# Routing of a mixture of experts woven into the output products, and combine weights applied after the experts

**Profiler page.** How to read it: one execution, slowest core, us unless ns; L and a number is a source line. 1 busy time by engine, 2 the same in 40 slices (tenths; PEclk the granted TensorE clock), 3 DMA queues, 4 the chain that set the end, 5 groups by cost and what they waited for, 6 DMA issues and landing times.

```text
span 443.8 us, 9604 instructions
## 1 busy us (share of the span) xinstructions
PE 374.6 (84%) x2974; PEld 289.1 (65%) x2975; DVE 251.3 (57%) x845; ACT 165.8 (37%) x325; POOL 160.6 (36%) x181
## 2 busy tenths in 40 slices
PE   1568576899958895939999999999999999999656
PEld 1466342444437843716989889898899889999522
DVE  3302221210069537587878778777687777875744
ACT  1211110201233402602556556565565555656400
POOL 1523150000000002003675656665675655665310
PEclk9988996899976597978999999999999999999959
DMA  7999863999360000101799999998998995224896
GB/s 267 322 335 361 307 212 128 375 418 401 73 257 31 3 0 31 66 0 49 230 315 313 339 323 312 330 310 313 305 324 301 317 294 176 74 86 127 262 383 241
DMA packets 34016, 103.29 MB, mean 233 GB/s; under 512 B 8318, under 2 KB 8550, under 8 KB 33450
## 3 DMA queue, kind: packets, MB, share of 16 engines
q1 hardware_dynamic: 21002, 77.41, 50.1%
q0 software_dynamic: 12960, 25.20, 17.0%
HBM read 97.56 MB, written 17.01 MB: 258 GB/s over the span
## 4 chain that ended last, share of the span: by engine, by line
PE 33%; DMA 10%; issue 5%; DVE 4%; POOL 3%; ACT 1%; POOLq 0%; DVEq 0%; ACTq 0%
PE bank L1121 19%; DMA gathered<-tokens,idx 7%; PE bank L1128 6%; PE bank L1100 4%; PE bank L1074 2%; DMA places<-rows 2%; POOL rows L1090 1%; DMA rows<-eo,idx 1%; PE bank L1374 1%; POOL gathered L1085 1%; DVE pick L1068 1%; PE bank L1379 1%; DVE dn_lo L1296 1%; DVE hid L1286 0%; DVE hid_hi L1289 0%
## 5 line engine op out<-in xcount | busy, mean ns | idle before, releaser
L1121 PE MATMUL bank<-slotT,places 128*128 128x112 f32 x1008 | 127.2, 279 | 0.9 <-DVE hid_lo L1291 0.5
L1121 PEld LDWEIGHTS bank<-slotT,places 128*128 128x128 f32 x1008 | 117.5, 192 | 2.1 <-DVE hid_lo L1291 0.7
L1085 POOL DMA_INDIRECT gathered<-tokens,idx x65 | 64.8, 997 | 88.1 <-DVE idx L1081 83.4
L1090 POOL DMA_INDIRECT rows<-eo,idx x65 | 69.3, 1066 | 27.5 <-issue 23.7
L1068 DVE TENSOR_SCALAR pick<-slot_no,jtab,gpos 128x112 bf16<-128x112 bf16 x260 | 62.3, 311 | 0.4 <-PEq L787 0.3
L1344 ACT ACTIVATE eo<-bank,wslot 112x512 f32<-112x512 f32 x65 | 44.7, 688 | 27.9 <-PE bank L1128 27.9
L1286 DVE TENSOR_TENSOR hid<-sil,bank 128x112 f32<-128x112 f32 x65 | 17.6, 271 | 47.2 <-ACT sil L1339 47.2
L1296 DVE TENSOR_TENSOR dn_lo<-places,dn_hi 128x512 fp32r<-128x512 f32 x63 | 43.6, 692 | 0.0
L1350 ACT ACTIVATE slotT<-bank 128x448 f32<-128x448 f32 x65 | 34.9, 537 | 18.9 <-PE bank L1100 18.6
L1339 ACT ACTIVATE sil<-bank 128x112 f32<-128x112 f32 x65 | 17.1, 264 | 60.6 <-PE bank L1121 60.6
L1334 ACT ACTIVATE dn_hi<-places 128x512 fp32r<-128x512 f32 x63 | 39.7, 629 | 0.0
(11 more groups left out here) (190 smaller groups left out, 499.1 us busy)
## 6 DMA issues: line engine op xcount, KB each, us to landing
places<-in_w_expert SPq DMA_DIRECT2D x63, 768.0 KB, 7.6
places<-rows SPq DMA_DIRECT2D x7, 1024.0 KB, 8.0
cbuf<-in_ctx_both SPq DMA_DIRECT2D x16, 256.0 KB, 6.0
cbuf<-in_ctx_both POOLq DMA_DIRECT2D x16, 256.0 KB, 6.1
places<-in_ctx_both SPq DMA_DIRECT2D x16, 256.0 KB, 6.4
places<-in_ctx_both POOLq DMA_DIRECT2D x16, 256.0 KB, 6.0
places<-in_w_qkv SPq DMA_DIRECT2D x2, 1536.0 KB, 7.7
last<-in_w_expert SPq DMA_DIRECT2D x2, 768.0 KB, 21.8
```

The costliest lines, as they stand in the source:

```text
L1085: return nc.gpsimd.indirect_dma_start(gathered[0:slots, b], None, tokens, bass.IndirectOffsetOnAxis(ap=idx[0:slots, u, 0:1], axis=0), boun ...
L1090: return nc.gpsimd.indirect_dma_start(rows, bass.IndirectOffsetOnAxis(ap=idx[0:slots, u, 1:2], axis=0), eo[0:slots, b], None, bounds_check ...
L1121: ins = nc.tensor.matmul(bank[:, 2 + b, half * SL:(half + 1) * SL], gate_w(w, half, k), slotT[:, b, k], start=(k == 0), stop=(k == KD - 1))
```

**Starting point.**

| | us |
|---|---|
| median of 3 runs (range) | 449.43 (443.36 to 454.06) |
| the profiled execution's own time | 445.74 |
| its span | 443.8 |
| PE busy in the span | 374.6 (84%) |
| DVE busy | 251.3 (57%) |
| ACT busy | 165.8 (37%) |
| POOL busy | 160.6 (36%) |
| choice of experts for all tiles (chosen_b, L856) written | 184.9 |
| the eight shared down product records (L1374) | 5.7, mean 855 ns |
| the four adds of the shared expert (L1262) | 3.0 |
| the turns and router products, 174.6 to 182.4 | 3.8 and 4.4 busy |

**Computes.**

```python
h = layernorm(x)                                   # (512, 512)
shared = silu(h @ shared_gate.T) * (h @ shared_up.T) @ shared_down.T
shared = sigmoid(h @ shared_expert_gate.T) * shared
probs = softmax(h @ router.T)                      # 64 experts
top_vals, top_idx = top_k(probs, 8)
top_vals /= top_vals.sum(-1)                       # combine weights
out = sum over the 8 chosen experts e of  top_vals[e] * (silu(g) * u) @ down[e].T,  g, u = split(h @ gate_up[e].T)
x = x + out + shared
```

**Change tried.** After each tile's output product its norm, turn, router product and choice follow, interleaved with the products of the next tiles. The constants are made during attention, the block between choice and experts is gone, and the normalized tokens are stored tile by tile. A token's place is counted per expert instead of over all slots, so that a pick compares the places of one expert with 1 to 112 in one instruction. The info table has three columns instead of six. The overflow counts are made between the first picks, and the shared expert's gate and up products are spread between them, its down products come after the last item. Combine weights are computed in parts during items 4 to 13 and applied when ranks are read back: by TensorE with diagonal matrices of the weights for ranks 1, 3, 5 and 7, and by VectorE as scaled adds for ranks 0, 2, 4 and 6. GpSimd has a loop of its own.

```diff
+
+                    def norm_ffn(j):
+
                         vec.wait_ge(y_done, j + 1)
                         nc.vector.tensor_tensor(xt[:, j], bank[:, 4 + j], xt[:, j], ALU.add).then_inc(x2_ready, 1)
                         vec.wait_ge(x2_ready, j + 1)
                         norm_stats(j)
+                        vec.wait_ge(ln_step, FFN + 4 * j + 1)
+                        nc.vector.bn_aggr(mv[:, j], stats[:, j]).then_inc(ln_step, 1)
+                        vec.wait_ge(ln_step, FFN + 4 * j + 2)
+                        nc.vector.tensor_scalar(var[:, j:j + 1], mv[:, j, 1:2], EPS, None, ALU.add).then_inc(ln_step, 1)
+                        vec.wait_ge(std_ready, 2 + j + 1)
+                        nc.vector.reciprocal(rstd[:, j:j + 1], std[:, j:j + 1]).then_inc(ln_step, 1)
+                        vec.wait_ge(ln_step, FFN + 4 * j + 4)
+                        nc.vector.tensor_scalar(xn[:, j], xt[:, j], mv[:, j, 0:1], rstd[:, j:j + 1],
+                                                ALU.subtract, ALU.mult).then_inc(xn_ready, 1)
+
+                    def choose(j):
+
+                        logits_j = bank[:, 4 + j, 0:E]
+                        vec.wait_ge(logit_done, j + 1)
+                        nc.vector.max(top8[:, j], logits_j).then_inc(step, 1)
+                        vec.wait_ge(step, 2 * j + 1)
+                        nc.vector.tensor_scalar(nl[:, j:j + 1], top8[:, j, 0:1], -1.0, None, ALU.mult).then_inc(nl_ready, 1)
+                        nc.vector.match_replace(rest[:, j % 2], top8[:, j], logits_j, -3.0e38).then_inc(step, 1)
+                        vec.wait_ge(step, 2 * j + 2)
+                        if j >= 2:
+                            vec.wait_ge(chosen_ready, j - 1)
+                        nc.vector.tensor_tensor(chosen_b[:, j], rest[:, j % 2], logits_j, ALU.not_equal
+                                                ).then_inc(chosen_ready, 1)
+
+                    norm_ffn(0)
+                    norm_ffn(1)
+                    norm_ffn(2)
+                    choose(0)
+                    norm_ffn(3)
+                    choose(1)
+                    choose(2)
+                    choose(3)
...
+
+                    def project(j):
                         pe.wait_ge(oT_ready, j + 1)
                         for k in range(KD):
                             ins = nc.tensor.matmul(bank[:, 4 + j], oT[:, k, j * P:(j + 1) * P], wout_sb[:, k],
                                                    start=(k == 0), stop=(k == KD - 1))
                         ins.then_inc(y_done, 1)
 
+                    def turn_ffn(j):
+                        pe.wait_ge(xn_ready, 2 * NT + j + 1)
+                        pe.wait_ge(oT_ready, j % 2 + 1)
+                        if j >= 2:
+                            pe.wait_ge(xT_ready, 2 * NT + j - 1)
+                        for k in range(KD):
+                            ins = nc.tensor.transpose(bank[:, j % 2, k * P:(k + 1) * P],
+                                                      xn[:, j, k * P:(k + 1) * P], ident[:])
+                        ins.then_inc(xT_done, 1)
+
+                    def router(j):
+                        pe.wait_ge(x2_ready, j + 1)
+                        pe.wait_ge(xT_ready, 2 * NT + j + 1)
+                        for k in range(KD):
+                            ins = nc.tensor.matmul(bank[:, 4 + j, 0:EO], xT[:, k, j * P:(j + 1) * P],
+                                                   wr_sb[:, k], start=(k == 0), stop=(k == KD - 1))
+                        ins.then_inc(logit_done, 1)
+
+                    project(0)
+                    project(1)
+                    turn_ffn(0)
+                    project(2)
+                    turn_ffn(1)
+                    router(0)
+                    project(3)
+                    turn_ffn(2)
+                    router(1)
+                    turn_ffn(3)
+                    router(2)
+                    router(3)
...
-                    chain(nc.vector.tensor_copy(info[:, :, :, 3], comb[:]))
-                    chain(nc.vector.tensor_tensor(left[:, 0], comb[:], info[:, :, :, 3], ALU.subtract))
-                    chain(nc.vector.tensor_copy(info[:, :, :, 4], left[:, 0]))
-                    chain(nc.vector.tensor_tensor(left[:, 1], left[:, 0], info[:, :, :, 4], ALU.subtract))
-                    nc.vector.tensor_copy(info[:, :, :, 5], left[:, 1]).then_inc(cast, 1)
-
...
-                return one(E if e is None else e)
-
-            def pick_slots(b, jcol, col):
-
+            def pick_slots(b, col):
+
+                return nc.vector.tensor_tensor(pick[:, b], slot1[:].unsqueeze(1).broadcast_to([P, NT, SL]),
+                                               posp[:, :, col].broadcast_to([P, NT, SL]), ALU.is_equal)
+
+            def pick_over(b, o, col):
+
+                return nc.vector.scalar_tensor_tensor(
+                    out=pick[:, b], in0=slot1[:].unsqueeze(1).broadcast_to([P, NT, SL]), scalar=over_slot[:, o],
+                    in1=posp[:, :, col].broadcast_to([P, NT, SL]), op0=ALU.add, op1=ALU.is_equal)
+
+            def index_products(b, col, at):
                 for t in range(NT):
-                    ins = nc.vector.tensor_scalar(pick[:, b, t], slot_no[:, 0:SL], jcol, gpos[:, t, col],
-                                                  ALU.add, ALU.is_equal)
-                return ins
-
-            def index_products(b, col):
-                for t in range(NT):
-                    ins = nc.tensor.matmul(bank[0:SL, 7, 0:NCOL], pick[:, b, t], info[:, t, col].rearrange("p a c -> p (a c)"),
+                    ins = nc.tensor.matmul(bank[0:SL, 7, at:at + NCOL], pick[:, b, t],
+                                           info[:, t, col].rearrange("p a c -> p (a c)"),
                                            start=(t == 0), stop=(t == NT - 1))
                 return ins
 
-            def slot_numbers(u, done):
-
-                nc.vector.tensor_reduce(wslot[:, u:u + 1], bank[0:SL, 7, 3:NCOL], AX_X, ALU.add).then_inc(done, 1)
-                nc.vector.tensor_scalar(idx[:, u], bank[0:SL, 7, 1:3], bank[0:SL, 7, 0:1], float(NONE),
-                                        ALU.add, ALU.add).then_inc(done, 1)
+            def slot_numbers(u, at, done):
+
+                return nc.vector.tensor_scalar(idx[:, u], bank[0:SL, 7, at + 1:at + 3], bank[0:SL, 7, at:at + 1],
+                                               float(NONE), ALU.add, ALU.add).then_inc(done, 1)
...
-            PE_RANKS = (3, 5, 7)
-            DVE_RANKS = (0, 1, 2, 4, 6)
+            PE_RANKS = (1, 3, 5, 7)
+            DVE_RANKS = (0, 2, 4, 6)
+            diag = xT[:].rearrange("p k (t q) -> p (k t) q", q=P)
+            FRONT = 3
+            OV_U, OV_G, OV_AT = GROUP - 1, GB - 1, 2 * NCOL
             SUM_BANK = (0, 1, 6, 7)
...
+                    for n in range(FRONT):
+                        gather_item(n, n % GROUP)
                     overflow_items(pool, ov_step)
-
-                    def step(q, m):
-                        if exists(q, m + 5):
-                            n, u = item(q, m + 5), (m + 5) % GROUP
-                            pool.wait_ge(idx_ready, n * 2 + 2)
-                            at_least(pool, sT_done, n - GB + 1)
-                            move(gather, u % GB, u, ld_g[u % GB])
-                        if exists(q, m - 1):
-                            n, u = item(q, m - 1), (m - 1) % GROUP
-                            pool.wait_ge(eo_ready, n + 1)
-                            move(scatter, u % EB, u, st_e[u % EB])
-
-                    groups(pool, step, 6)
+                    for n in range(FRONT, AHEAD):
+                        gather_item(n, n % GROUP)
+                    for n in range(HEAD):
+                        gather_item(n + AHEAD, (n + AHEAD) % GROUP)
+                        scatter_item(n, n % GROUP)
+                    with pool.Fori(0, TURNS) as q:
+                        for m in range(GROUP):
+                            gather_item(q * GROUP + (HEAD + m + AHEAD), (HEAD + m + AHEAD) % GROUP)
+                            scatter_item(q * GROUP + (HEAD + m), (HEAD + m) % GROUP)
+                    for n in range(PIPED - AHEAD, PIPED):
+                        scatter_item(n, n % GROUP)
...
+                    def positions():
+                        vec.wait_ge(route_done, PLACES)
+                        nc.vector.scalar_tensor_tensor(
+                            out=posp[:], in0=bank[:, 0, 0:NT * E].rearrange("p (t e) -> p t e", t=NT), scalar=1.0,
+                            in1=chosen_b[:], op0=ALU.add, op1=ALU.mult).then_inc(route_step, 1)
+                        vec.wait_ge(route_step, 1)
...
+                        elif i <= TOP:
+                            k, done = i - 1, NT + 1 + 2 * (i - 1)
+                            vec.wait_ge(w_step, done)
+                            nc.vector.scalar_tensor_tensor(out=part_w[:], in0=ranks[:], scalar=float(k), in1=lexp[:],
```

(146 more changed lines are left out.)

411 lines of the change are left out of this document (153 added, 258 removed).

**Effect.** New time over old: 0.954, so faster.

The changed kernel takes 425.64 us in the median of four runs (423.4 to 428.5). The kernel before, now with four runs, stands at 446.77 us (443.36 to 454.06). The ratio is 0.954, interval 0.947 to 0.962: faster by about 21 us. The profiled execution took 427.36 us.

What follows compares the result with a forecast made beforehand. TensorE was taken to bound the kernel from the first expert product on; bringing that product from 207.4 to about 194 us saves 13.5 us, with 0 us at the end. 449.4 - 13.5 gives 436 us, range 428 to 444.

Steps and rivals of the forecast that it cites:

- the place: Before the loop: first expert product at about 194 us, 13.5 us earlier, passing through the loop undiminished; 0 us at the end.
- The way to the other side: Before the loop and at the end: overflow counts and 15 us of VectorE work eat the gain and more; then 452 us.
- the waits up to the last choice: Before the last choice: one wait near the first normalization, one near the last; last choice at 182 us against 184.9 before.
- The first term: Start of the sum to the last choice: 9.7 us of output products on TensorE, first at 159.8 us.
- from choice to first pick: Between last choice and first pick: two short product groups, a position step and a copy, some 3 us instead of 11.2.
- from first pick to first expert product: Before the loop: first pick at 185 us, first expert product at about 194 us, shared gate-up products filling TensorE.
- nothing for the loop: Expert loop: TensorE bounds it, so lighter VectorE picks and dropped weight sums count for nothing.

**Why the prediction was wrong in its size.**

**The main cause.** The change made the kernel faster because the way from the output products to the first expert product got shorter. In the profiled executions the first expert product starts at 191.5 instead of 207.4 us, 15.9 of the 18.1 us between the spans. TensorE waited 1.7 instead of 5.4 us for normalized tiles and 0.9 instead of 6.1 us for picks, and its mean clock from the output products on was 0.93 instead of 0.83 of the full one. Undoing the interleaving alone took the kernel from 425.6 to 437.2 us; computing the combine weights ahead of the first pick alone took it to 441.2 us.

**The clock.** These two costs add up to more than the whole gain, 27 against 21 us. In both traces TensorE also fell to 1.2 GHz for longer: 23.9 and 20.5 us behind the output products, against 3.4 us in the changed kernel. With seven products that nobody reads added to the order without interleaving, that time was 3.4 us and the kernel took 432.2 instead of 437.2 us. The Trainium skill, "TensorE: Matmul & The Clock Gate", section "Why this matters for your kernels", advises against idle gaps between bursts of products because the clock halves behind them. The trace of the kernel before agrees: from 169.5 to 174.6 us TensorE did 0.25 us of work, and from 172.8 us it had half its clock. Router products took 6.9 us at half clock and 4.0 us at the full one. But the clock also differs between executions: with only the shared down products moved, the trace had half the clock for 17.1 us, all of it ahead of the point where that kernel differs from the changed one. So the 3.4 us of the changed kernel's single trace may be in part luck, and the clock's share of the gain is known only roughly.

**Right: the place.** I had said that the gain lies ahead of the loop, that it passes through the loop whole, and that the end stays. An expert product is reached 15.9 us earlier, and the loop gives none of it back. The end took 26.1 instead of 25.4 us: scaled rank adds (10.9 us) and shared work went into idle time of VectorE, which fell from 10.3 to 4.7 us. The way to the other side that I had feared, overflow counts that hold TensorE up and 15 us of VectorE work at the end, didn't come: among TensorE's waits ahead of the loop is none for an overflow count.

**Where the missing 10.4 us are.** I predicted 436 and measured 425.6 us. The base that I subtracted from, 449.4 us, was the median of three runs that lay 11 us apart; with a fourth it is 446.8, which is 2.7 us. The medians differ by 3.0 us more than the spans of the two profiled executions, 21.1 against 18.1. The way to the first expert product gave 15.9 us instead of 13.5, that is 2.4 us, the loop gave 2.9 us instead of nothing, and the end took 0.7 us. Later runs of the kernel before had medians of 443.7 us (ten runs) and 443.4 us (six), so the gain is probably nearer to 18 than to 21 us, and more than half of the miss lies in the base. The range began at 428 us, too high for that base and for the two other terms.

**Wrong: the waits up to the last choice.** I summed output products of 9.7 us from a first start at 159.8 us, 8 us of turns and logits, and some 4.5 us for two waits, which put the last choice at 182 us. It was written at 176.6 us; in the kernel before it was 184.9, so it came 8.3 us earlier and not 2.9. Measured were 15.1 us of output products from 153.8 us, 2.5 us of turns and 4.0 us of logits, and one wait of 1.7 us. The first term was misread: the products start at 154.6 us in the kernel before and take 14.4 us, since the row came from a query whose window opened at 160 us; its count, 21 where the full listing has 32, should have told me. But the late start and the short length nearly cancel, by luck: the products end at 169.0 us, and the sum has them end at 169.5. The terms that were too large are the waits, 1.7 us and not 4.5, since the second never came, and the turns and logits, 6.5 us and not 8, since the turns took 2.5 us at the full clock where they had taken 3.8.

**Nearly right: from choice to first pick.** I expected 3 us instead of 11.2, and it took 2.1. The weights, their split into three columns and the positions over all slots left this chain.

**Wrong: from first pick to first expert product.** I expected 9 us and it took 12.8, against 11.3 before. I had put the shared gate and up products at nothing, as work that fills TensorE's idle time. They take 9.8 us of TensorE and stand between the first picks in its order, and 8.1 us of them lie on the chain that ended last. This took back 3.8 of the 6.3 us by which the first pick came earlier than I had summed, so the total of 15.9 us lies near 13.5 partly because two errors offset each other.

**Wrong: nothing for the loop.** The loop took 208.1 instead of 211.0 us (209.7 us in a second trace with the loop of the kernel before). I had judged it by 56 us near its end, where TensorE idled 0.2 us; over the whole loop it idled 4.2 us in the kernel before and 2.1 us in the changed one. With VectorE's four picks and a sum per item put back the loop took 209.8 us, and TensorE's waits for gathered tokens went from 0.6 back to 1.7 us, as in the kernel before (1.6). The whole kernel took 428.1 instead of 425.6 us, within the noise. So VectorE's lighter load is up to 1.7 of the 2.9 us; the rest isn't isolated. TensorE's median step between items is 3.13 us in both kernels; what changed is the sum of the excesses over it.

**Not foreseen: the clock as a term.** I read 0.81 and 0.50 of the full clock in the two idle stretches and priced only the idle time, at no cost for the products behind it; what that left out is told above.

**What to carry to other kernels.**

Price a serial stage twice: the engine's idle time, and what its next products cost at half clock; here the two were of one size, 5.7 and 5.9 us in the traces, 6.5 and 5.0 us in the medians. Costs that are each measured by putting one part back need not add up, so where they may share such a clock test one of them with the clock held up. Run the base often enough before subtracting from it. And ask for the first start of an operation over the whole span before building a sum on it, since a window cuts the list without a word.

**What the runs showed of the hardware.**

One compare of 448 elements per partition with two tensors took 616 ns on VectorE; four of 112 elements with one tensor and a per-partition scalar took 242 ns each, 968 together. So one operation saved a third, not three quarters. The Trainium skill, "VectorE: DVE Perf Modes", section "Why `tensor_tensor` can't do 2×_2P or 4×", says that these modes fetch more than one element of a tensor at a time through both read ports, and that a second tensor takes one of the ports. The 1.38 ns per element here agree with an operation in neither of them.

Added products are not free even where TensorE is idle: eight of them cut the half-clock time of the kernel before from 17.1 to 10.2 us and still made it 1.4% slower. Four of them stood ahead of the end of a program block, and VectorE waited 2.7 us for that; the rest of the loss isn't traced.

With the interleaving undone TensorE stayed at half clock for 23.9 us, from 172.2 to 196.1 us, although it was busy for 6.02 of the 7.00 us from 178 to 185 us.

The same code can get another clock in another execution. Behind the output products, and before the first point where their code differs, the trace of the changed kernel had the full clock from 155.4 to 179.3 us; the one with four picks per item lost it at 171.2 us, and the one with the shared down products moved at 172.2 us, for 17.1 us.
